# Mixture-of-experts stage: two down products moved later, inner halves computed as a pair, rounded copies issued one expert later

## The diff under test

On PE, the down products of experts 6 and 7 of the chunk before each move one place later: 6 from ahead of the centring matmuls to behind the `up` of expert 1, 7 from ahead of the mean-square matmuls to behind them. On DVE, both `hidden` of an expert come ahead of both `weighted`. On ACT, the first half's `high` moves from behind its own expert's second gelu to behind the next expert's first gelu, and the second half's from there to behind the next expert's second gelu. POOL's `rest` follows, and the two of expert 0 come behind `sq_lo`.

```diff
@@ POOL
                     if c:
+                        rest(m, E - 1, 0)
                         rest(m, E - 1, 1)
-                    if b:
-                        rest(i, 0, 0)
                     if a:
                         pool.wait_ge(s["sq_hi"], j + 1)
...
                     if b:
+                        rest(i, 0, 0)
                         rest(i, 0, 1)
...
-                        rest(i, E - 1, 0)
@@ PE
                         up(i, bpar, 0)
                         by_weight(i, bpar, 0)
-                    if c:
-                        down(m, E - 2)
                     if a:
...
                         mm(bank[6][:, 0:CHUNK], ones_c[:, :], h_lo[:, :], start=True, stop=False)
...
                         up(i, bpar, 1)
                         by_weight(i, bpar, 1)
                     if c:
-                        down(m, E - 1)
+                        down(m, E - 2)
                     if a:
                         pe.wait_ge(s["sq_lo"], j + 1)
...
+                    if c:
+                        down(m, E - 1)
                     if b:
                         up(i, bpar, 2)
@@ ACT
                         gelu(i, 0, 0)
                     if c:
+                        high(m, E - 1, 0)
+                    if b:
+                        gelu(i, 0, 1)
+                    if c:
                         high(m, E - 1, 1)
-                    if b:
-                        gelu(i, 0, 1)
-                        high(i, 0, 0)
...
                         gelu(i, 1, 0)
+                        high(i, 0, 0)
+                        gelu(i, 1, 1)
                         high(i, 0, 1)
-                        gelu(i, 1, 1)
...
                         high(i, 2, 1)
-                        high(i, 3, 0)
...
                         gelu(i, 4, 0)
+                        high(i, 3, 0)
+                        gelu(i, 4, 1)
                         high(i, 3, 1)
-                        gelu(i, 4, 1)
-                        high(i, 4, 0)
...
                         for e in range(5, E):
                             gelu(i, e, 0)
+                            high(i, e - 1, 0)
+                            gelu(i, e, 1)
                             high(i, e - 1, 1)
-                            gelu(i, e, 1)
-                            high(i, e, 0)
@@ DVE
                 def expert(i, e):
-                    for c in range(2):
-                        hidden(i, e, c)
-                        weighted(i, e, c)
+                    hidden(i, e, 0)
+                    hidden(i, e, 1)
+                    weighted(i, e, 0)
+                    weighted(i, e, 1)
...
                         hidden(i, 4, 0)
+                        hidden(i, 4, 1)
                         weighted(i, 4, 0)
...
-                        hidden(i, 4, 1)
                         weighted(i, 4, 1)
                         hidden(i, 5, 0)
+                        hidden(i, 5, 1)
                         weighted(i, 5, 0)
...
-                        hidden(i, 5, 1)
                         weighted(i, 5, 1)
```

More of the change, by code:

```diff
@@ L1127, in step @@
                     if c:
-                        high(m, E - 1, 1)
+                        high(m, E - 1, 0)
                     if b:
                         gelu(i, 0, 1)
-                        high(i, 0, 0)
+                    if c:
+                        high(m, E - 1, 1)
                     if a:
```

## The computation

```python
logits = x @ router_w + router_b
top_w, sel = jax.lax.top_k(logits, TOP_K)          # TOP_K = 2
top_w = jax.nn.softmax(top_w, axis=-1)
tok_w = jnp.zeros((T, E), x.dtype).at[jnp.arange(T)[:, None], sel].add(top_w)

def body(acc, params):                              # one of 8 experts
    Wgu, bgu, Wd, bd, w_e = params
    gu = x @ Wgu + bgu
    gate, up = jnp.split(gu, 2, axis=-1)            # 256 wide each
    act = (up + 1.0) * quick_gelu(gate)
    out = act @ Wd + bd
    return (acc + out * w_e[:, None], None)
```

## Where the time went without the edit

| | |
|---|---|
| median of three runs | 3070.98 us (3065.46 to 3072.82) |
| profiled execution: its time, its span | 3063.41 us, 3061.6 us |
| PE busy over the span | 2675.6 us (87%) |
| DVE, ACT, POOL busy over the span | 2241.8 us (73%), 2056.3 us (67%), 1141.6 us (37%) |
| in 1500 to 1700 us (experts): PE, weight loads | 195.05 us, 186.96 us of 200 |
| in 1500 to 1700 us: DVE, ACT, POOL | 146.41 us, 145.31 us, 125.71 us of 200 |
| granted TensorE clock in 1500 to 1700 us | 1.00 |

### Profiler output for the unedited kernel

One profiled execution on the slowest core, in us unless ns is written; L12 is line 12 of the kernel. 1 busy time (PEld: TensorE's weight loads), 2 busy tenths in 40 slices (PEclk: granted clock), 3 DMA queues, 4 the chain that ended last, 5 costly groups with the idle time before them and its releaser, 6 DMA issues. The chain is left out here.

```text
span 3061.6 us, 53095 instructions
## 1 busy us (share of the span) xinstructions
PE 2675.6 (87%) x14540; PEld 2284.4 (75%) x14540; DVE 2241.8 (73%) x6777; ACT 2056.3 (67%) x4409; POOL 1141.6 (37%) x1368
## 2 busy tenths in 40 slices
PE   8789999999999999599999999988885777777766
PEld 6578888888888888589999999956654555555555
DVE  4366677667667664577777777784669999999997
ACT  1255555565665554577777777676578999999986
POOL 0033344344344334366666666603202222222221
PEclk9899999999999999799999999999987888787878
DMA  8432332332332331200000000000000000000000
GB/s 322 131 75 70 77 71 64 77 75 62 75 77 64 70 77 39 72 1 1 0 0 0 0 0 0 0 0 0 0 0 1 4 9 6 8 6 8 6 9 14
DMA packets 101217, 120.13 MB, mean 39 GB/s; under 512 B 18609, under 2 KB 93745, under 8 KB 100978
## 3 DMA queue, kind: packets, MB, share of 16 engines
q1 hardware_dynamic: 100674, 117.95, 14.6%
q10 hardware_dynamic: 432, 0.99, 0.1%
HBM read 38.66 MB, written 4.72 MB: 14 GB/s over the span
## 5 line engine op out<-in xcount | busy, mean ns | idle before, releaser
L958 POOL TENSOR_TENSOR moe_g_lo<-moe_hid,moe_g_hi 128x384 fp32r<-128x384 f32 x384 | 388.8, 1018 | 279.2 <-ACT moe_g_hi L1114 258.7
L1213 DVE SCALAR_TENSOR_TENSOR moe_hid<-banks,moe_up_b,moe_gel 128x384 f32<-128x384 f32 x384 | 236.3, 615 | 135.5 <-ACT moe_gel L1106 135.5
L569 PE MATMUL banks<-att_u_hi,att_m_lo 128*128 128x288 f32 x1024 | 330.9, 323 | 2.7 <-DVE att_z L836 1.3
L1106 ACT ACTIVATE moe_gel<-banks,moe_up_b 128x384 f32<-128x384 f32 x384 | 223.5, 582 | 149.6 <-PE banks L1011 143.8
L570 PE MATMUL banks<-att_u_hi,att_m_hi 128*128 128x288 f32 x1024 | 302.1, 295 | 0.0
L571 PE MATMUL banks<-att_u_lo,att_m_hi 128*128 128x288 f32 x1024 | 301.2, 294 | 0.0
L1009 PE MATMUL banks<-moe_x_hi,moe_w_lo 128*128 128x384 f32 x768 | 270.4, 352 | 23.9 <-DVE moe_hid L1213 19.6
L518 POOL TENSOR_TENSOR att_zs<-att_z 128x576 f32<-128x576 f32 x128 | 201.8, 1599 | 191.5 <-ACT att_z L734 126.5
L1011 PE MATMUL banks<-moe_x_hi,moe_w_hi 128*128 128x384 f32 x768 | 258.7, 337 | 0.0
L1010 PE MATMUL banks<-moe_x_lo,moe_w_hi 128*128 128x384 f32 x768 | 258.4, 336 | 0.0
L1221 DVE TENSOR_TENSOR moe_hid<-moe_hid,banks 128x384 f32<-128x384 f32 x384 | 213.1, 555 | 47.4 <-PE banks L1019 9.1
(11 more groups left out here) (368 smaller groups left out, 8193.4 us busy)
## 6 DMA issues: line engine op xcount, KB each, us to landing
x<-in_x SPq DMA_DIRECT2D x32, 858.0 KB, 4.7
att_kk<-att_k_hi SPq DMA_DIRECT2D x256, 72.0 KB, 2.1
att_kk<-att_k_lo SPq DMA_DIRECT2D x256, 72.0 KB, 2.1
att_qq<-att_q_hi SPq DMA_DIRECT2D x256, 72.0 KB, 2.1
att_qq<-att_q_lo SPq DMA_DIRECT2D x256, 72.0 KB, 2.1
out_tokens<-pat_final SPq DMA_DIRECT2D x24, 192.0 KB, 2.1
fold_w<-in_att_w SPq DMA_DIRECT2D x1, 2048.0 KB, 17.7
moe_stage<-in_moe_up SPq DMA_DIRECT2D x8, 256.0 KB, 3.2
```

Source lines behind the costliest of these rows:

```text
L569: mm(out, w["m_lo"][:, m], u_hi[:, of_head(h)], start=h == 0, stop=False)
L958: nc.gpsimd.tensor_tensor(g_lo[e % 2][:, half_], hid[e % 2][:, half_], g_hi[e % 4][:, half_].bitcast(F32), ALU.subtract).then_inc(s["g_lo" ...
L1106: f(gel[c][:, :], bank[2 * c][:, 0:CHUNK], ACT.Gelu_apprx_sigmoid, bias=up_b[:, 4 * e + c:4 * e + c + 1]).then_inc(s["gelu"], 1)
L1213: v.scalar_tensor_tensor(out=rows, in0=bank[2 * c + 1][:, 0:CHUNK], scalar=up_b1[:, m:m + 1], in1=gel[c][:, :], op0=ALU.add, op1=ALU.mult) ...
```

## On the chip

The edit saved 0.89% of the run time.

The changed kernel takes 3043.05 us (3041.41 to 3043.66, 4 runs) against 3071.64 us before (3065.46 to 3072.82): ratio 0.9911, 95% interval 0.9897 to 0.9925, or 28.6 us less. The range of 3052 to 3075 us does not hold it. The profiled executions differ less, 3042.75 against 3063.41 us: the execution profiled before was faster than all others of that kernel, and that is part of the story.

What follows compares the result with a forecast made beforehand. The prediction took PE's list, with its waits for DVE's hidden halves, as the bound: 0.4 us a chunk over 22 chunks, 9 us, less 1 us for casts, gives 3071 - 8 = 3063 us, 8 times in 10 within 3052 to 3075 us.

Steps and rivals of the forecast that it cites:

- what paces the stage: Experts' stage: PE's own list sets the pace and loses 46.4 us waiting for DVE's hidden halves, 1.93 us per chunk.
- the new wait at expert 1: PE ahead of expert 1's hidden half: moving down 6 opens a 0.25 us wait, which vanishes in the one before expert 3.
- the term for the wait ahead of expert 3: PE's 0.89 us wait ending a chain on ACT, with one more cast but no waiting for PE: 0.1 us back.
- the second half of expert 3: PE's wait for expert 3's second hidden half: 0.2 us back from DVE's new order.
- experts 5 and 6: PE's 0.85 us of waits there: only 0.2 to 0.3 us back, as weightings and router work come later.
- The sum: Whole stage: 0.4 us a chunk over 22 steady chunks, 9 us, less 1 us for casts at the stage's end.
- one chunk stood for all: Waits read in the one chunk shown gave 0.4 us, taken for all 22 steady chunks.
- The strongest way to slower: PE waits 0.5 us more for centring's low part or expert 1's hidden, 0.3 us for late weightings of experts 4-6: 3080 us.

## Afterwards

### Why the prediction was wrong

**The outcome and its cause.** The change gave 28.6 us (3071.64 to 3043.05 us) where 8 us were predicted. Two causes make it up. With the router's small tiles moved to PSUM, where most of DVE's operations on them are no longer held up by POOL, the same reordering is worth 21.0 us (3051.55 to 3030.54 us), 0.95 us in each chunk of 384 tokens: shorter waits of PE, most of them for the hidden halves of the experts. This is the main cause, shown in two parts: with the tiles in PSUM, undoing PE's part (the two down products moved later) makes a chunk 0.83 us longer, and undoing DVE's part (both hidden ahead of both weightings) 0.72 us. What the late copies on ACT and POOL are worth beside these two was not measured. The other 7 to 8 us are meetings: a small operation of DVE that begins while a subtraction of POOL runs lasts to that subtraction's end. Moving the tiles to PSUM takes 19.9 us off the kernel before and only 12.5 us off the changed one (3043.05 to 3030.54 us). Between the profiled executions it takes 10.9 us off the one (3063.41 to 3052.52 us) and 10.3 us off the other (3042.75 to 3032.45 us), nearly the same. So the difference is measured in the medians, but the chunks that make it stand in no trace.

**Right: what paces the stage.** The prediction said that PE's own list sets the pace and that its losses are waits for hidden halves, 46.4 us in the profile. They fell to 10.1 us, and 16.0 us of a new wait, ahead of expert 5's weight product, came in their place.

**Right: the new wait at expert 1.** The prediction had it at 0.25 us, as the down product of expert 6 no longer fills the gap (its own figures, 1603.36 less 1603.15, give 0.21 us). It measured 0.26 us in each chunk. As forecast, it was outweighed by the shorter wait ahead of expert 3, 0.91 us before and 0.27 us after.

**Wrong: the term for the wait ahead of expert 3.** The step that failed read: the 0.89 us ahead of expert 3 end a chain on ACT, which gets one more cast but no longer waits for PE; "I give it 0.1 us". Measured, ACT's list from expert 0's first gelu to expert 2's fell from 9.00 to 8.51 us, and PE's waits in experts 0 to 3 from 1.11 to 0.53 us: 0.58 us, where the prediction had 0.3 us with the second half of expert 3. The waits for PE were there, 0.3 us of ACT's list: with the two down products moved and the copies and DVE's order left as before, the list took 8.68 us. The cast was there too, 0.48 us. What the term left out is ACT's larger wait: ahead of the squares it stood idle 0.56 us for DVE's first weighting. With the copies late that wait was gone, in all kernels that had them. Both other parts were needed as well: with PE's part undone ACT waited 0.60 us for the centring product instead, and with DVE's part alone 1.32 us for the weighting.

**About right by size, for an incomplete reason: experts 5 and 6.** The prediction had 0.2 to 0.3 us back of the two waits, because router work and weightings come later by as much. As means of the 17 middle chunks the waits went from 0.93 us to 0.72 us, 0.21 us back. But 0.33 us of the 0.71 us left ahead of expert 5's weight product are DVE operations held up by POOL: with the small tiles in PSUM that wait is 0.38 us.

**The sum.** Its terms as written, 0.2 to 0.3, 0.2 and 0.1 us, add up to 0.5 to 0.6 us a chunk, but 0.4 us were taken. The slip is small: 0.55 us would have given 3060 us.

**Wrong: one chunk stood for all.** The sum took one ordinary chunk times 22. The profile held chunks of 31.6 us at the stage's start, and the longest wait in the list of waits was 1.2 us, where the chunk read had 0.89 us. Nor was it asked why the profiled execution (3063.41 us) was faster than the median of before (3070.98 us). In the long chunks a DVE operation of 24 columns took 0.88 to 1.03 us instead of 0.18 us, because it began just behind a POOL subtraction. That the median execution had more of these than the profiled one is inferred from the 19.9 us that moving the tiles to PSUM gave; it stands in no trace. As an estimate from the profiles, of the 20.6 us that the forecast fell short some 7 us are the ordinary chunk (0.73 us shorter instead of 0.4, 22 times), some 4 us the long chunks in the profile, and some 8 us the distance between the profiled executions and the medians (20.7 against 28.6 us).

**The strongest way to slower.** The prediction gave, as the strongest way to a slower kernel, that the late weightings cost PE 0.3 us, and the centring's low part or the hidden half of expert 1 0.5 us more. A wait for a late weighting came (0.71 us ahead of expert 5's weight product, in place of 0.44 us each ahead of the second halves of experts 5 and 6); the second did not, POOL's part was ready in time. It did come where POOL's and ACT's late order was missing: with PE's part alone the centring waits 0.53 us in each chunk.

The Trainium skill, in "SBUF — State Buffer", section "Who interferes with whom", says that VectorE and GpSimd share a port pair as an exclusive lock, taken by a VectorE instruction in a two-port mode, or with two SBUF inputs if the GpSimd instruction reads SBUF, and: "Issue order, not op shape, decides who blocks." The traces agree: 0.18 us ahead of POOL's operation and 0.99 us behind it for the same cast, and free of it at 0.19 us with its output in PSUM. Looked for in the trace of before, this would have shown that chunks of 30.27 and of 31.63 us both occur.

### What to carry to other kernels

When engines pass work in a ring, look in each stretch for the idle time on the engine whose list is longest there, and ask of every wait in it, the short ones too, whether the new order takes it away; here 0.97 us of waits went and a cast of 0.48 us came. Two stretches with different limits must both be relieved: here the change without PE's part gave 0.12 us, and without DVE's part 0.23 us, of 0.95 us a chunk. And before reading one period of a loop, list the lengths of all of them and the spread of the executions: a period that jumps points to two operations that race for the same thing.

### What the runs showed of the hardware

- A DVE operation on 24 columns in SBUF takes 0.15 to 0.19 us alone. If an operation of POOL started first, it lasted to that operation's end (0.27 to 1.04 us). It held for subtractions, additions, multiplications and comparisons of two SBUF tensors and for the cast of the indices from uint32 to fp32. It did not hold for the two casts of the router weights from fp32 to fp32r: with DVE's part undone they ran beside POOL in 0.17 us. Finding the index (0.15 us) and operations of 384 columns with one PSUM operand (0.54 to 0.62 us) did not slow down beside POOL.
- With one operand or the output in PSUM the same small operations took 0.15 to 0.19 us beside POOL. Moving the tiles there gave 19.9 us on the kernel before and 12.5 us on the changed one, of some 3050 us. The spare columns lay in a bank that was not otherwise in use at that point of the chunk.
- The meeting can settle into a state that repeats: with DVE's part undone each of the middle chunks had it (31.12 to 31.18 us), with PE's part alone the chunks switched between 29.9 and 30.7 us.
